# A graph layer's prologue: bf16 parts subtracted from PSUM, edge offsets by columns, range check by maxima and minima

## The edit

Four things, all in the prologue; the first pass, the loop and the tail are untouched.

1. take_off: TensorE multiplies the bf16 part by a bf16 identity, 490 columns at a time, into the two banks of `pa` in turn, and VectorE subtracts each piece from there: 8 pieces for hi, 8 for mid.
2. Offsets: ten tensor_scalar operations (eight of 128 columns, two of 512) subtract a per-partition first node, held in fp32 in `row_first`, and write bf16 into `rel_out` at once. Their squares and the high parts are made by ScalarE; VectorE makes the low parts, from PSUM, where TensorE has placed the high part (4 pieces of 512).
3. Range check: maximum over window - 1 or minimum under 0, of the bf16 offsets; eight counts instead of four.
4. Order. VectorE: casts of the weights, offsets, check, take_off(0), flag, w3q zeroed, low parts, take_off(1). ScalarE: the squares, then the six DMAs of we_stack, then split(1) and split(2), then the roots. TensorE: the pieces of hi behind the last kept quad of p_table, the count behind them, then the pieces of the squares and of mid.

```diff
-        rel, rel_sq = r_sb[0:ROWS, 0, :], r_sb[0:ROWS, 1, :]
+        row_first = sb("row_first", [ROWS, 10])
+        rel_sq = r_sb[0:ROWS, :, :]
...
+        def part_at(k):
+            return pa[:, k % 2, :]
...
@@ scalar queue
+            act.wait_ge(rel_made, 1)
+            for k in range(2):
+                nc.scalar.square(rel_sq[:, k, :], rel_out[:, 3 * k, :]).then_inc(rel_squared, 1)
+                act.wait_ge(rel_squared, k + 1)
+                nc.scalar.copy(rel_out[:, 3 * k + 1, :], rel_sq[:, k, :]).then_inc(rel_high, 1)
+            act.wait_ge(we_ready, 1)
+            for k, (_, part) in enumerate(STACK):
+                act.dma_start(we_stack[k * EROWS:(k + 1) * EROWS, 0:M1],
+                              we_split[:, ("hi", "mid", "lo").index(part), :]).then_inc(we_placed, 16)
             split(1)
             split(2)
             for c in range(N_LN, N_LN + N_RAW_EARLY):
                 ln_root(c)
-            act.wait_ge(we_ready, 1)
-            for k, (_, part) in enumerate(STACK):
-                act.dma_start(we_stack[k * EROWS:(k + 1) * EROWS, 0:M1],
-                              we_split[:, ("hi", "mid", "lo").index(part), :]).then_inc(we_placed, 16)
...
@@ tensor queue
+            def place(k, part):
+                wait(pe, part_off, k - 1)
+                nc.tensor.matmul(part_at(k)[0:part.shape[0], 0:part.shape[1]],
+                                 ident_b[0:part.shape[0], 0:part.shape[0]], part, start=True,
+                                 stop=True).then_inc(part_placed, 1)
+            pe.wait_ge(ident_ready, 1)
+            pe.wait_ge(split_step, 1)
+            for k in range(OFF_N):
+                place(k, splits[:, 0, k * OFF_F:(k + 1) * OFF_F])
+            pe.wait_ge(bad_ready, 1)
+            nc.tensor.matmul(pd[0:1, 0, 0:8], ones[:, :], bad[:, 4:12], start=True, stop=True).then_inc(bad_counted, 1)
+            for k in range(REL_N):
+                pe.wait_ge(rel_high, k // 2 + 1)
+                place(OFF_N + k, rel_out[:, k // 2 * 3 + 1, k % 2 * GROUP:(k % 2 + 1) * GROUP])
+            pe.wait_ge(split_step, 3)
+            for k in range(OFF_N):
+                place(OFF_N + REL_N + k, splits[:, 1, k * OFF_F:(k + 1) * OFF_F])
+            pe.wait_ge(part_off, 2 * OFF_N + REL_N)
...
@@ vector queue
             def take_off(s):
-                dve.wait_ge(split_step, 2 * s + 1)
-                V.tensor_tensor(edge_f, edge_f, splits[:, s, :], ALU.subtract).then_inc(split_step, 1)
+                for k in range(OFF_N):
+                    n = s * (OFF_N + REL_N) + k
+                    part = edge_f[:, k * OFF_F:(k + 1) * OFF_F]
+                    dve.wait_ge(part_placed, n + 1)
+                    V.tensor_tensor(part, part, part_at(n)[:, 0:OFF_F], ALU.subtract).then_inc(part_off, 1)
+                dve.wait_ge(part_off, n + 1)
+                dve.sem_inc(split_step, 1)
...
-            take_off(0)
...
-            for k, (at_base, n_base, window) in enumerate(((0, 8, TWIN), (8, 2, WIN))):
-                steps_f = ROW_F // n_base
-                link(V.tensor_tensor(rel.rearrange("p (b f) -> p b f", b=n_base),
-                                     dst_i.rearrange("p (b f) -> p b f", b=n_base),
-                                     row_base[:, at_base:at_base + n_base].unsqueeze(2).to_broadcast(
-                                         [ROWS, n_base, steps_f]), ALU.subtract))
-                V.tensor_copy(rel_out[:, 3 * k, :], rel)
-                link(V.tensor_tensor(rel_sq, rel, rel, ALU.mult))
-                link(V.tensor_copy(rel_out[:, 3 * k + 1, :], rel_sq))
-                link(V.tensor_tensor(rel_out[:, 3 * k + 2, :], rel_sq, rel_out[:, 3 * k + 1, :], ALU.subtract))
-                link(V.tensor_scalar(rel, rel, -(window - 1) / 2.0, None, ALU.add))
-                link(V.tensor_tensor(rel, rel, rel, ALU.mult))
-                V.tensor_reduce(bad[0:ROWS, 2 * k:2 * k + 1], rel[:, 0:ROW_LAST], AX, ALU.max)
...
+            link(V.tensor_copy(row_first[:, :], row_base[:, :]))
+            for k, (at_base, n_base) in enumerate(((0, 8), (8, 2))):
+                n = ROW_F // n_base
+                for b in range(n_base):
+                    last = V.tensor_scalar(rel_out[:, 3 * k, b * n:(b + 1) * n], dst_i[:, b * n:(b + 1) * n],
+                                           row_first[:, at_base + b:at_base + b + 1], None, ALU.subtract)
+            link(last)
+            dve.sem_inc(rel_made, 1)
+            for k, window in enumerate((TWIN, WIN)):
+                for at_bad, op in ((0, ALU.max), (2, ALU.min)):
+                    V.tensor_reduce(bad[0:ROWS, at_bad:at_bad + 1], rel_out[:, 3 * k, 0:ROW_LAST], AX, op)
+                    link(V.tensor_reduce(bad[0:ROWS - 1, at_bad + 1:at_bad + 2],
+                                         rel_out[0:ROWS - 1, 3 * k, ROW_LAST:ROW_F], AX, op))
+                V.tensor_scalar(bad[:, 4:6] if k == 0 else bad[:, 8:10], bad[:, 0:2], float(window - 1), None, ALU.is_gt)
+                last = V.tensor_scalar(bad[:, 6:8] if k == 0 else bad[:, 10:12], bad[:, 2:4], 0.0, None, ALU.is_lt)
+                link(last)
+            dve.sem_inc(bad_ready, 1)
+            take_off(0)
+            dve.wait_ge(bad_counted, 1)
+            V.tensor_reduce(flag[0:1, 0:1], pd[0:1, 0, 0:8], AX, ALU.max).then_inc(flag_ready, 1)
+            V.memset(w3q[:, :, :, :], 0.0)
+            for k in range(REL_N):
+                row = slice(k % 2 * GROUP, (k % 2 + 1) * GROUP)
+                dve.wait_ge(part_placed, OFF_N + k + 1)
+                V.tensor_tensor(rel_out[:, k // 2 * 3 + 2, row], rel_sq[:, k // 2, row], part_at(OFF_N + k)[0:ROWS, :],
+                                ALU.subtract).then_inc(part_off, 1)
+            dve.wait_ge(part_off, OFF_N + REL_N)
             dve.sem_inc(rel_ready, 1)
             take_off(1)
```

More of the change, by code:

```diff
@@ L42 @@
 SPLIT_F = EROWS * EP // P
+OFF_N, OFF_F = 8, SPLIT_F // 8
+REL_N = 2 * ROW_F // GROUP
 BODY = 4
@@ L146, in graph_layer @@
         s_diag = sb("s_diag", [M1, C])
-        bad = sb("bad", [P, 8])
+        bad = sb("bad", [P, 12])
         flag = sb("flag", [1, 1], i32)
@@ L167, in graph_layer @@
         h_zeroed = sem("h_zeroed")
+        ident_ready = sem("ident_ready")
+        part_placed = sem("part_placed")
+        part_off = sem("part_off")
+        rel_made = sem("rel_made")
+        rel_squared = sem("rel_squared")
+        rel_high = sem("rel_high")
         rel_ready = sem("rel_ready")
@@ L890, in _ @@
                 ln_apply(c)
-            take_off(0)
             dve.wait_ge(we_in, 16)
             dve.wait_ge(consts_in, 16)
-            V.tensor_copy(ident_b[:, :], ident[:, :])
+            V.tensor_copy(ident_b[:, :], ident[:, :]).then_inc(ident_ready, 1)
             link(V.tensor_copy(we_split[:, 0, :], we5[:, :]))
@@ L906, in _ @@
             dve.wait_ge(dst_in, 48)
-            for k, (at_base, n_base, window) in enumerate(((0, 8, TWIN), (8, 2, WIN))):
-                steps_f = ROW_F // n_base
-                link(V.tensor_tensor(rel.rearrange("p (b f) -> p b f", b=n_base),
-                                     dst_i.rearrange("p (b f) -> p b f", b=n_base),
-                                     row_base[:, at_base:at_base + n_base].unsqueeze(2).to_broadcast(
-                                         [ROWS, n_base, steps_f]), ALU.subtract))
-                V.tensor_copy(rel_out[:, 3 * k, :], rel)
-                link(V.tensor_tensor(rel_sq, rel, rel, ALU.mult))
-                link(V.tensor_copy(rel_out[:, 3 * k + 1, :], rel_sq))
-                link(V.tensor_tensor(rel_out[:, 3 * k + 2, :], rel_sq, rel_out[:, 3 * k + 1, :], ALU.subtract))
-                link(V.tensor_scalar(rel, rel, -(window - 1) / 2.0, None, ALU.add))
-                link(V.tensor_tensor(rel, rel, rel, ALU.mult))
-                V.tensor_reduce(bad[0:ROWS, 2 * k:2 * k + 1], rel[:, 0:ROW_LAST], AX, ALU.max)
-                link(V.tensor_reduce(bad[0:ROWS - 1, 2 * k + 1:2 * k + 2], rel[0:ROWS - 1, ROW_LAST:ROW_F], AX, ALU.max))
-                last = V.tensor_scalar(bad[:, 4 + 2 * k:6 + 2 * k], bad[:, 2 * k:2 * k + 2], (window / 2.0) ** 2, None,
-                                       ALU.is_gt)
@@ L924, in _ @@
-            last.then_inc(bad_ready, 1)
+            link(V.tensor_copy(row_first[:, :], row_base[:, :]))
[6 more added lines that the diff above has]
+            dve.sem_inc(rel_made, 1)
@@ new lines, in _ @@
+            for k, window in enumerate((TWIN, WIN)):
+                for at_bad, op in ((0, ALU.max), (2, ALU.min)):
+                    V.tensor_reduce(bad[0:ROWS, at_bad:at_bad + 1], rel_out[:, 3 * k, 0:ROW_LAST], AX, op)
+                    link(V.tensor_reduce(bad[0:ROWS - 1, at_bad + 1:at_bad + 2], rel_out[0:ROWS - 1, 3 * k, ROW_LAST:ROW_F],
+                                         AX, op))
+                V.tensor_scalar(bad[:, 4:6] if k == 0 else bad[:, 8:10], bad[:, 0:2], float(window - 1), None, ALU.is_gt)
```

(6 more changed lines are left out.)

## The computation

```python
h = maximum(layernorm(x), 0)                      # 6250 x 96
node = bn(relu(h @ W_node + b_node))              # batch norm over the nodes
edge = bn(relu(edge_attr @ W_edge + b_edge))      # edge_attr is 100000 x 4
msg = bn(relu(concat([h[src], h[dst], edge], 1) @ W_msg + b_msg))
out = x + segment_sum(msg, dst) + node
```

## Baseline

| | |
|---|---|
| median of three runs | 1020.24 us (1019.5 to 1021.5) |
| profiled execution | 1019.37 us, its span 1017.6 us |
| busy: PE, PEld, DVE, ACT, POOL | 757.2, 617.0, 529.4, 361.7, 751.2 us |
| of POOL: gathers of p_table, of x | 734, mean 945 ns; 48, mean 1193 ns |
| the ended-last chain's largest shares | POOL 25%, issue 20%, DMA 14%, SP's queue 14%, DVE 10% |

### Its profile

The page is one execution under the profiler, slowest core; times in us unless marked ns, Lnnn a source line. Parts: engine busy times, 40 slices in busy tenths (PEclk is TensorE's granted clock), DMA queues, the critical chain, the costliest instruction groups (busy, mean ns, idle before and its releaser), DMA issues.

```text
span 1017.6 us, 20372 instructions
## 1 busy us (share of the span) xinstructions
PE 757.2 (74%) x4800; PEld 617.0 (61%) x4800; DVE 529.4 (52%) x1401; ACT 361.7 (36%) x620; POOL 751.2 (74%) x786
## 2 busy tenths in 40 slices
PE   2605876662899999999999876777677776777777
PEld 2504652220788888888888765656566565666563
DVE  8796879997455555555555423222333332332225
ACT  4714788882333333333333311111112211211110
POOL 6887777777777777777777777777777777777770
PEclk9857898985799999999999978888787878978889
DMA  9574433335333333333333332222222222222223
GB/s 296 154 275 118 119 78 87 85 89 141 73 73 74 72 76 71 74 72 75 72 74 71 74 65 60 61 56 59 56 62 58 59 60 55 62 56 61 57 47 99
DMA packets 94002, 87.15 MB, mean 86 GB/s; under 512 B 65445, under 2 KB 70069, under 8 KB 93832
## 3 DMA queue, kind: packets, MB, share of 16 engines
q0 software_dynamic: 25024, 38.49, 17.6%
q1 hardware_dynamic: 68352, 47.05, 17.4%
q10 hardware_dynamic: 584, 1.22, 0.4%
HBM read 68.80 MB, written 14.54 MB: 82 GB/s over the span
## 4 chain that ended last, share of the span: by engine, by line
POOL 25%; issue 20%; DMA 14%; SPq 14%; DVE 10%; PE 9%; ACT 5%; ACTq 1%; DVEq 1%; POOLq 0%
POOL ring L467 25%; DMA ring<-p_table,src_idx 11%; SPq L439 9%; DVE edge_st L942 4%; ACT r_sb L578 3%; SPq L432 2%; PE pc L671 2%; DMA xs<-x_stack 2%; PE pd L774 2%; DMA big_a<-zeros 1%; PE pa L696 1%; PE pc L763 1%; SPq L430 1%; DVE ln_buf L857 1%; SPq L416 1%
## 5 line engine op out<-in xcount | busy, mean ns | idle before, releaser
L467 POOL DMA_INDIRECT ring<-p_table,src_idx x734 | 693.7, 945 | 223.8 <-issue 199.7
L774 PE MATMUL pd<-hm 128*97 128x193 f32 x1564 | 328.6, 357 | 116.7 <-ACT hm L626 116.6
L774 PEld LDWEIGHTS pd<-hm 128*97 128x97 f32 x1564 | 261.1, 177 | 135.7 <-ACT hm L626 96.9
L626 ACT ACTIVATE hm<-pc 128x384 f32<-128x384 f32 x196 | 96.4, 492 | 485.7 <-DVE pc L1016 481.8
L1016 DVE TENSOR_TENSOR pc<-pc,ring 128x384 f32<-128x384 f32 x196 | 110.6, 564 | 273.0 <-POOLq L494 251.6
L763 PE MATMUL pc<-w3q,r_sb 128*128 128x96 f32 x1564 | 232.8, 296 | 1.1 <-DMA w3q<-q_table 1.1
L763 PEld LDWEIGHTS pc<-w3q,r_sb 128*128 128x128 f32 x1564 | 208.9, 208 | 1.4 <-ACT r_sb L616 1.3
L1005 DVE TENSOR_SCALAR hm<-pb 128x384 f32<-128x384 f32 x196 | 109.1, 557 | 106.9 <-PE pb L748 58.3
L616 ACT ACTIVATE r_sb<-pa 128x512 f32<-128x512 f32 x196 | 116.4, 594 | 60.6 <-PE pa L742 57.8
L942 DVE BATCH_NORM_STATS2 edge_st<-r_sb 96x512 f32 (+1 forms) x196 | 121.2, 673 | 18.8 <-ACT r_sb L578 17.4
L742 PE MATMUL pa<-xs,we_stack 128*128 128x512 bf16 x196 | 84.1, 429 | 23.7 <-DMA xs<-x_stack 23.3
(11 more groups left out here) (112 smaller groups left out, 364.8 us busy)
## 6 DMA issues: line engine op xcount, KB each, us to landing
w3q<-q_table SPq DMA_DIRECT2D x782, 11.2 KB
ring<-p_table,src_idx POOLq DMA_INDIRECT x734
xs<-x_stack SPq DMA_DIRECT2D x98, 72.0 KB
x_stack<-ring SPq DMA_DIRECT2D x6, 980.0 KB, 7.6
xs<-x_stack SPq DMA_DIRECT2D x98, 60.0 KB, 1.8
ring<-in_x_nodes SPq DMA_DIRECT2D x5, 480.0 KB, 8.7
big_a<-zeros SPq DMA_DIRECT2D x1, 2400.0 KB, 13.4
p_table<-ring SPq DMA_DIRECT2D x12, 192.0 KB, 2.5
```

Of the source, the lines that this page charges most:

```text
L467: nc.gpsimd.indirect_dma_start(out=ring[:, tile * C:(tile + 1) * C], out_offset=None, in_=table, in_offset=bass.IndirectOffsetOnAxis(ap=id ...
L626: nc.scalar.activation(hm[:, j, 0:n, WIN:WIN + C], pc[:, j % 2, 0:n * C].rearrange("p (t c) -> p t c", c=C), ACT.Relu).then_inc(msg_relu, 1)
L774: last = nc.tensor.matmul(pd[0:M1, j % 2, 0:HW], hm[:, j, t, WIN:HW], hm[:, j, t, :], start=(t == 0), stop=(t == n - 1))
```

## On the chip

Faster: a run takes 1.3% less time than it did.

| | before | after |
|---|---|---|
| median of four runs each | 1020.61 us | 1006.89 us (1005.94 to 1007.18) |
| ratio | | 0.9865, 95% interval 0.9847 to 0.9882 |
| profiled execution, its span | 1019.37, 1017.6 us | 1005.94, 1004.2 us |

The change takes off 13.7 us.

The account below looks back on a forecast made before the run. POOL's gathers were taken as a clock that sets the end, plus a fixed tail. Stops of 11.8 us removed less 0.4 us added gave 11.4 us, so 1020.24 us to 1008.8 us, range 1007.5 to 1011.8.

Parts of the forecast that it names:

- The bound: POOL's gathers, one each 1.25 us, never stop from 3.95 us on; the end is that clock plus a fixed tail.
- The stops: Prologue gathers held up by VectorE operations with both inputs in SBUF, 6.58 to 75.83 us; all 11.8 us come back.
- SBUF with PSUM costs nothing: The new prologue subtractions with one operand in PSUM don't stop a gather; price taken as zero.
- C: Rival: the new subtractions with one PSUM operand stop gathers all the same, 3.7 us in all, 1012.5 us; chance 0.02.
- (a): Ten new tensor_scalar operations, about 32.5 to 35.5 us, touch two or three gathers; 0.3 us added, bounds zero and 1.3.
- (b): Line 966, a VectorE operation, meets the gathers at another phase; -0.2 to +0.8 us, taken +0.1.
- (c): Two 0.25 us subtractions of we5, moved to about 31 us, can meet a gather; 0 to 0.25 us, taken 0.
- (d): The flag that p_table's first gather needs comes near 53.2 us, 11 us ahead of need, so nothing is paid.
- read before 55: Sign to look for in the prologue afterwards: the flag is read before 55 us.
- (e): ScalarE's new order, squares and we_stack's DMA issues first: the first pass starts about as before, by 2 us either way.
- (f): The edge loop has 43 us of slack before POOL needs its first addition; POOL meets it near 495 us.
- the 22 us behind that ... the same in both kernels: The tail behind the last gather's landing, statistics, 13 matmuls and output, was taken as 22 us before and after.

Follow-up runs that it names:

- e8: The changed kernel with 13 memsets of w3q in front of the reading of the flag, so that the flag comes late; 1017.99 us.
- e4: The changed kernel with the old offsets, squares and range check (two inputs in SBUF) put back at their new place in the order; 1011.14 us.
- e5: The changed kernel with the old take_off put back, one subtraction of 3920 columns with both inputs in SBUF; 1013.74 us.
- e1: The changed kernel run again as it is, in another series; 1005.71 us.
- e3: The changed kernel with 2 instead of 9 spare matmuls ahead of the last statistics; 1007.94 us.
- e12: The changed kernel repeated as it is, in a further series; 1007.24 us against 1019.54 for the kernel before.
- e13: The kernel before with 20 more one-column memsets on VectorE where it waits for the zeroing of the sums; 1016.71 us, ratio 0.9990.
- e14: The kernel before, unchanged, run again for a second profile of its tail; 1017.34 us.
- e2: The kernel before with 17 instead of 9 spare matmuls ahead of the last statistics; 1017.83 us.
- e6: The changed kernel with four added subtractions of 1024 columns, both inputs in SBUF, in VectorE's idle stretch; 1006.64 us.
- e7: The changed kernel with five added fp32 copies of 1536 columns, SBUF to SBUF, in VectorE's idle stretch; 1007.78 us.
- e15: The kernel before with 2 instead of 9 spare matmuls ahead of the last statistics; 1019.13 us.

## Afterwards

### Why the prediction was wrong, point by point

- **The bound.** POOL as a clock from 3.9 us to the last gather: right, and shown by e8.
- **The stops.** 11.8 us forecast to go. From the first gather to p_table's first it was 71.88 us before (3.95 to 75.83) and 60.20 after (3.90 to 64.10), 11.68 less. Right, cause included (e4, e5).
- **SBUF with PSUM costs nothing.** Right: ten gathers started under lines 922 and 969, the longest took 0.95 us; C is out. In the whole trace of before 55 gathers start inside line 1016, none over 0.95 us.
- **(a) The tensor_scalar.** 0.3 us forecast, 0.08 measured: of the two late gathers only the one of 39.05 us runs beside the ten (37.12 to 39.65 us). The ten took 2.53 us, not 3: the eight short ones took 1.67 us, 0.21 each where I had 0.26. **(b)** line 966, now 1010: 0.46 us instead of 0.24, +0.2 where I took +0.1; in the other profiles of kernels that have it 0.17 to 0.62. **(c)** 0 forecast, at most 0.08 measured: the late gather of 35.23 us ran beside casts of the weights and the first of the two subtractions (35.59 to 35.84), and the one of 36.56, started in the last 0.01 us of the second, took 0.94. Together the clock gave 11.38 us, 11.4 forecast, and the last gather 980.68, 980.6 forecast.
- **(d) The flag.** 53.2 us forecast, 56.95 measured, so the sign "read before 55" did not come. A part cost 0.62 us, not 0.68; but the loads of x landed later in this execution (statistics from 8.89 us, 6.35 before), so TensorE came to the pieces at 51.4 instead of 47.4. In three later profiles of this prologue (e1, e3, e12) TensorE came at 46.9 to 47.4 and the flag was read at 52.6 to 52.8: the working was right, and the 4 us are those of the loads. 7 us of lead were left of 11, and nothing was paid.
- **(e) The first pass.** Forecast as before (80.27 us), by 2 us either way; measured 86.11, 5.8 us later. Some 4 us of that are the late loads: in e1, e3 and e12 the pass begins at 81.92, 81.43 and 82.25 us, 1.2 to 2.0 later than before. The six issues of we_stack's DMAs took 7.2 us in ScalarE's queue, where I had 4.3 to 5.8. It cost nothing, because of (f).
- **(f) The slack.** The loop's first addition came at 265.58 us, POOL needed it at 304; the meeting point is 493 us, 495 forecast. Right.
- **The step that failed** is the first paragraph's "the 22 us behind that ... the same in both kernels". The code is the same, the time isn't: 25.54 us and 23.52. 1.70 us are the clock that TensorE was granted in the output matmuls, 0.40 VectorE's pause; 0.13 went back in the landing of the last gather. The pause goes with the amount of VectorE's code ahead of it, which the change lengthens (e13). The clock is in part luck of the profile: the kernel before keeps it in some executions (e14) and not in others. The trace that I predicted from had the slow matmuls, and I took a span of one execution as a constant. I also widened the range by the spread of three runs as if it were noise around one value. In e2's series the runs of before lie in two groups; the four runs of this comparison (1019.5 to 1021.5) are too few to tell in which they are, and only the profiled one is known to have the long tail. In e1's series, where 11 of 15 runs of before have the short span, the gain is 12.5 us, nearer to the sum. Why the same idle stretch of 1.81 us ends with the clock kept or fallen stays open.

### What to carry to other kernels

When GpSimd's gathers set the time, a VectorE operation with two inputs in SBUF, or a long fast copy from SBUF to SBUF, is paid by the gather that starts under it; feed the second input from PSUM, or move the operation to ScalarE; cutting it into short pieces should help too, but was not tried by itself. A tail that both versions share still has to be costed by its clock: look at the granted clock of each tail matmul in the one profile, and compare the runs for two groups before taking a tail as constant. A few hundred nanoseconds of idle TensorE more or less may decide there whether microseconds are lost.

### What the runs showed that I had not expected

- A stop can put POOL and VectorE in step: four operations of 1.22 us at POOL's own pace of 1.25 us cost 0.95 us in all, while the old check's cost 2.3 us a pass (e6).
- A fast copy from SBUF to SBUF delays a gather at its start and again 0.12 us from its end; five of them, in 5.05 us, cost 1.84 us (e7).
- Twenty idle instructions on VectorE took 0.4 us off a pause 750 us later (e13).
- 7 matmuls of 512 columns left out ahead of an idle stretch cost 2.3 to 2.5 us of tail (e3, e15), more than the 1.5 us they take to run.
